# Key and value quantization of the second attention layer spread over three engines, with another order of the steps

## What was changed

In layer two ScalarE takes the keys out of PSUM with the scale and the bias in one operation, as it does for q. VectorE takes the values with one multiply and add, and does the clip and the rounding. GpSimd makes the two key copies and the store of the values, as an add of the negated zero point and a multiply. Three constants (`kbias`, `minus_z` and a rescaled `bv`) are made once. The values' projection moves from PSUM bank 7 to 6, after the reads of q and k there, and the output projection from 7 to 5. All four engines get a new order in their step; the turned output and the output projection come one step later, norms and gathers one step earlier.

```diff
+kbias = sb("kbias", [P, KD])
+minus_z = sb("minus_z", [P, 1])
...
-            if layer == 1 and has(s + 3):
-                seen(pool, a["var"], s + 3)
-                seen(pool, a["xn"], s + 1)
-                pool.tensor_tensor(rstd[:, 1 - b:2 - b], varp[:, 1 - b:2 - b], minus_half[:, 0:1], ALU.pow).then_inc(a["rstd"], 1)
-            if layer == 1 and has(s + 1):
...
-                seen(pool, a["xn"], s + 1)
-                pool.tensor_tensor(resid[:, s + 1], resid[:, s + 1], bproj[:], ALU.add).then_inc(a["biased"], 1)
...
-            if layer == 1 and has(s + 5):
...
-                seen(pool, y_added_all, s + 3)
...
+        def keys(s, b):
+            if has(s):
+                seen(pool, a["chain"], s, 2, 2)
+                seen(pool, a["s_psum"], s - 2)
+                k = kv[:, b, 0:D].rearrange("p (k n) -> p k n", k=KD)
+                for e in range(2):
+                    ins = pool.tensor_scalar(k_pair[:, b, :, e, :], k, minus_z[:, 0:1], half_s[:, e:e + 1], ALU.add, ALU.mult)
+                ins.then_inc(a["k"], 1)
...
+        def v_store(s, b):
+            if has(s):
+                seen(pool, a["chain"], s, 2, 2)
+                seen(pool, a["o_psum"], s - 2)
+                pool.wait_ge(space_set, 1)
+                v = kv[:, b, D:2 * D].rearrange("p (h n) -> p h n", n=DH)
+                pool.tensor_scalar(V[:, b, :, 0:DH], v, minus_z[:, 0:1], kvs[:, 0:1], ALU.add, ALU.mult).then_inc(a["v"], 1)
...
+        def gather_routed(s, b):
+            if has(s):
+                seen(pool, y_added_all, s - 2)
...
-                    pool.indirect_dma_start(yrow[:, 1 - b, c, :], None, placed_y,
-                                            bass.IndirectOffsetOnAxis(ap=place[:, s + 5, c:c + 1].bitcast(U32), axis=0))\
-                        .then_inc(y_gathered[1 - b], 16)
+                    pool.indirect_dma_start(yrow[:, b, c, :], None, placed_y,
+                                            bass.IndirectOffsetOnAxis(ap=place[:, s, c:c + 1].bitcast(U32), axis=0))\
+                        .then_inc(y_gathered[b], 16)
...
+        def norm_scale(s, b):
+            if has(s):
+                seen(pool, a["var"], s)
+                seen(pool, a["xn"], s - 2)
+                pool.tensor_tensor(rstd[:, b:b + 1], varp[:, b:b + 1], minus_half[:, 0:1], ALU.pow).then_inc(a["rstd"], 1)
...
+        def add_bias(s):
+            if has(s):
+                seen(pool, a["xn"], s)
+                pool.tensor_tensor(resid[:, s], resid[:, s], bproj[:], ALU.add).then_inc(a["biased"], 1)
...
+        def quant_step(s, b):
+            v_store(s, b)
+            gather_routed(s + 6, b)
+            keys(s + 1, 1 - b)
+            add_bias(s + 3)
+            norm_scale(s + 4, b)
...
-            skewed(pool, step, SEQ, 5, 0)
+            skewed(pool, quant_step, SEQ, 6, 0)
...
-                if layer == 0:
-                    seen(pe, a["oT"], s - 1)
-                else:
-                    seen(pe, a["resid"], s - 1)
-                    seen(pe, a["v_read"], s + 3)
+                seen(pe, a["oT"], s - 1)
...
         def x_turn(s):
...
-                seen(pe, a["q"], s - 1)
-                seen(pe, a["k_read"], s - 1)
+                seen(pe, a["v_read"], s - 1)
...
+                        if layer == 1 and r == 1:
+                            seen(pe, a["resid"], s - 3)
...
         def project_values(s):
...
-                seen(pe, a["oT"], s - 4)
-                seen(pe, a["v_read"], s - 1)
+                seen(pe, a["q"], s)
+                seen(pe, a["k_read"], s)
...
-                    mm = pe.matmul(PS[:, 7, 0:D], xT[:, k, :], wqkv[layer][:, k, 2 * D:3 * D],
+                    mm = pe.matmul(PS[:, 6, 0:D], xT[:, k, :], wqkv[layer][:, k, 2 * D:3 * D],
...
         def out_proj(s):
...
+                seen(pe, a["resid"], s - 1)
...
-                    seen(pe, a["resid"], s - 1)
...
-                    seen(pe, a["v_read"], s + 4)
+                    seen(pe, a["pT"], s + 2, 4, 4)
...
-                    mm = pe.matmul(PS[:, 7 - (layer == 0), 0:D], oT[:, k, :], wout[layer][:, k, :], start=(k == 0), stop=(k == KD - 1))
+                    mm = pe.matmul(PS[:, 6 - layer, 0:D], oT[:, k, :], wout[layer][:, k, :], start=(k == 0), stop=(k == KD - 1))
...
         def step(s, b):
...
+            on_turn(s - 3)
+            x_turn(s + 2)
+            p_turn(s - 1, 1 - b, 0)
...
-            x_turn(s + 2)
-            on_turn(s - 2)
+            p_turn(s - 1, 1 - b, 1)
...
+            pv(s - 1, 1 - b)
+            out_proj(s - 3)
...
-            p_turn(s - 1, 1 - b, 0)
-            p_turn(s - 1, 1 - b, 1)
-            out_proj(s - 2)
-            pv(s - 1, 1 - b)
...
-            skewed(pe, step, SEQ, 2, 2)
+            skewed(pe, step, SEQ, 2, 3)
...
+                    seen(act, a["v"], s - 2)
+                    for k in range(KD):
+                        ins = nc.scalar.activation(kv[:, b, k * P:(k + 1) * P], PS[:, 6, D + k * P:D + (k + 1) * P], ACT.Identity,
+                                                   bias=kbias[:, k:k + 1], scale=kvinv[:, 0:1])
+                    ins.then_inc(a["k_read"], 1)
...
         def step(s, b):
+            o_copy(s - 3)
...
-            o_copy(s - 2)
+            p_copy(s - 1, 1 - b)
...
-            p_copy(s - 1, 1 - b)
+            exps(s, b)
...
-            exps(s, b)
...
-            skewed(act, step, SEQ, 2, 2)
+            skewed(act, step, SEQ, 2, 3)
...
+    dve.tensor_scalar(kbias[:], bqk[:, KD:2 * KD], kvinv[:, 0:1], kvz[:, 0:1], ALU.mult, ALU.add)
+    dve.tensor_scalar(bv[:], bv[:], kvinv[:, 0:1], kvz[:, 0:1], ALU.mult, ALU.add)
+    dve.tensor_scalar(minus_z[:], kvz[:], -1.0, None, ALU.mult)
...
-            dve.wait_ge(space_set, 1)
...
         def o_norm(s):
...
-            if layer == 1:
-                seen(dve, a["stats"], s + 5)
...
-        def fake_quant(s, b):
...
-            if has(s):
-                seen(dve, a["qk_psum"], s)
-                seen(dve, a["q"], s)
-                for k in range(KD):
-                    ins = dve.tensor_scalar(kv[:, b, k * P:(k + 1) * P], PS[:, 6, D + k * P:D + (k + 1) * P],
-                                            bqk[:, KD + k:KD + k + 1], None, ALU.add)
-                ins.then_inc(a["k_read"], 1)
+        def values(s, b):
+            if has(s):
...
-                dve.tensor_tensor(kv[:, b, D:2 * D], PS[:, 7, 0:D], bv[:], ALU.add).then_inc(a["v_read"], 1)
...
-        def fake_quant_end(s, b):
-            if has(s):
-                t = kv[:, b, :]
+                seen(dve, a["v"], s - 2)
+                dve.scalar_tensor_tensor(kv[:, b, D:2 * D], PS[:, 6, 0:D], kvinv[:, 0:1], bv[:], ALU.mult, ALU.add)\
+                   .then_inc(a["v_read"], 1)
...
+        def clip(s, b):
+            if has(s):
...
-                dve.tensor_scalar(t, t, kvinv[:, 0:1], kvz[:, 0:1], ALU.mult, ALU.add).then_inc(a["chain"], 1)
-                seen(dve, a["chain"], s, 1, 3)
-                dve.tensor_scalar(t, t, 0.0, 255.0, ALU.max, ALU.min).then_inc(a["chain"], 1)
-                seen(dve, a["chain"], s, 2, 3)
-                dve.tensor_scalar(t, t, ROUND, -ROUND, ALU.add, ALU.add).then_inc(a["chain"], 1)
-                seen(dve, a["chain"], s, 3, 3)
-                seen(dve, a["s_psum"], s - 2)
-                k = kv[:, b, 0:D].rearrange("p (k n) -> p k n", k=KD)
-                for e in range(2):
-                    ins = dve.tensor_scalar(k_pair[:, b, :, e, :], k, kvz[:, 0:1], half_s[:, e:e + 1], ALU.subtract, ALU.mult)
-                ins.then_inc(a["k"], 1)
...
-        def v_store(s, b):
...
-            if has(s):
-                seen(dve, a["o_psum"], s - 2)
-                v = kv[:, b, D:2 * D].rearrange("p (h n) -> p h n", n=DH)
-                seen(dve, a["k"], s)
-                dve.tensor_scalar(V[:, b, :, 0:DH], v, kvz[:, 0:1], kvs[:, 0:1], ALU.subtract, ALU.mult).then_inc(a["v"], 1)
+                dve.tensor_scalar(kv[:, b, :], kv[:, b, :], 0.0, 255.0, ALU.max, ALU.min).then_inc(a["chain"], 1)
...
+        def to_integer(s, b):
+            if has(s):
+                seen(dve, a["chain"], s, 1, 2)
+                dve.tensor_scalar(kv[:, b, :], kv[:, b, :], ROUND, -ROUND, ALU.add, ALU.add).then_inc(a["chain"], 1)
...
-                dve.tensor_tensor(resid[:, s], resid[:, s], PS[:, 7 - (layer == 0), 0:D], ALU.add).then_inc(a["resid"], 1)
+                dve.tensor_tensor(resid[:, s], resid[:, s], PS[:, 6 - layer, 0:D], ALU.add).then_inc(a["resid"], 1)
...
         def step(s, b):
-            seen(dve, y_added_all, s + 3)
-            norm(s + 2, b)
-            moments(s + 3, 1 - b)
+            add(s - 4)
+            values(s + 1, 1 - b)
+            largest(s, b)
+            clip(s + 1, 1 - b)
+            shift(s, b)
+            to_integer(s + 1, 1 - b)
...
-            moments_end(s + 3, 1 - b)
-            largest(s, b)
-            fake_quant(s + 2, b)
-            shift(s, b)
-            fake_quant_end(s + 2, b)
```

(14 more changed lines are left out.)

## The program it belongs to

```python
qkv = lora_linear(layernorm(h), w_attn, b_attn, la_attn, lb_attn)   # 16 heads of 16
q, k, v = split(qkv, 3)
def fake_quant(x, scale, zero_point):
    q = clip(round(x / scale + zero_point), 0, 255)
    return (q - zero_point) * scale
k, v = fake_quant(k), fake_quant(v)
scores = q @ k.T / 4, causal
out = softmax(scores) @ v
h = h + lora_linear(out, w_proj, b_proj, la_proj, lb_proj)
```

## The kernel as it stood

| | |
|---|---|
| time, median of 3 runs | 1453.91 us (1450.76 to 1456.36) |
| time of the profiled execution, and its span | 1456.09 us, 1454.3 us |
| busy over the span: TensorE, VectorE, ScalarE, GpSimd | 87%, 63%, 42%, 23% |
| attention of layer one, 225 to 440 us: TensorE and VectorE busy, granted clock | 199.06 us, 185.64 us, 1.00 |
| attention of layer two, 893 to 1279 us: TensorE and VectorE busy | 319.92 us, 324.65 us |
| the same stretch: ScalarE and GpSimd busy, granted clock | 187.30 us, 90.37 us, 0.92 |
| GpSimd, scale and shift of 128x256 (L476); start of a gather (L437); power for the norm (L427); bias add (L431) | 0.550 us, 0.972 us, 0.565 us, 0.716 us each |

### Its profile

How to read it: one execution, slowest core, us unless ns; L and a number is a source line. 1 busy time by engine, 2 the same in 40 slices (tenths; PEclk the granted TensorE clock), 3 DMA queues, 4 the chain that set the end, 5 groups by cost and what they waited for, 6 DMA issues and landing times.

```text
span 1454.3 us, 25583 instructions
## 1 busy us (share of the span) xinstructions
PE 1258.0 (87%) x9539; PEld 877.2 (60%) x9554; DVE 914.2 (63%) x1782; ACT 615.2 (42%) x1084; POOL 337.5 (23%) x439
## 2 busy tenths in 40 slices
PE   7999948999989999989999965888888888867777
PEld 4466626777764565556666644666666666635554
DVE  1422127999975633333333336888888888769996
ACT  1222237888872111113333321444444454635444
POOL 1000022332300475000000013222222222045553
PEclk9999979999999999999999986999999999979999
DMA  7321299333300122012222221000000000000000
GB/s 252 114 101 66 101 335 353 93 102 100 96 16 2 55 105 73 1 32 88 88 88 88 88 68 30 23 23 23 23 23 23 23 23 16 2 4 26 30 27 33
DMA packets 64055, 103.83 MB, mean 71 GB/s; under 512 B 9088, under 2 KB 47664, under 8 KB 63424
## 3 DMA queue, kind: packets, MB, share of 16 engines
q1 hardware_dynamic: 50528, 58.14, 11.9%
q0 software_dynamic: 13408, 44.05, 9.5%
HBM read 60.22 MB, written 41.94 MB: 70 GB/s over the span
## 4 chain that ended last, share of the span: by engine, by line
PE 62%; DVE 19%; issue 8%; ACT 6%; DMA 3%; POOL 1%; DVEq 0%; POOLq 0%; SPq 0%; ACTq 0%
PE banks L866 9%; PE banks L805 7%; PE banks L710 6%; PE banks L876 4%; PE banks L531 4%; PE banks L540 4%; PE banks L821 4%; PE banks L702 3%; DVE fp L1604 2%; PE banks L731 2%; PE banks L744 2%; DMA record<-qkv_table,idx 2%; PE banks L557 2%; PE banks L661 2%; DVE resid L1361 2%
## 5 line engine op out<-in xcount | busy, mean ns | idle before, releaser
L1298 DVE TENSOR_REDUCE rmax<-banks 128x16 f32<-128x2048 f32 x64 | 146.3, 2286 | 50.4 <-PE banks L661 50.4
L702 PE MATMUL banks<-ident,prob 128*128 128x128 f32 x1024 | 139.7, 279 | 22.1 <-ACT prob L1001 18.3
L1001 ACT COPY prob<-banks 128x512 f32<-128x512 f32 x256 | 137.7, 591 | 41.5 <-PE banks L702 41.4
L1305 DVE TENSOR_TENSOR prob<-banks,rmax 128x2048 f32<-128x2048 f32 x64 | 146.3, 2287 | 1.2
L702 PEld LDWEIGHTS banks<-ident,prob 128*128 128x128 f32 x1024 | 112.3, 141 | 44.8 <-ACT prob L1001 32.7
L866 PE MATMUL banks<-w_sb,exT 128*128 x288 | 138.1, 602 | 0.3 <-issue 0.3
L437 POOL DMA_INDIRECT yrow<-placed_y,place x64 | 62.2, 972 | 309.8 <-DMA placed_y<-ey 294.6
L1023 ACT ACTIVATE prob<-prob 128x2048 f32<-128x2048 f32 x64 | 122.4, 1913 | 17.7 <-DVE prob L1305 17.7
L1539 DVE SCALAR_TENSOR_TENSOR eact<-etanh,banks 128x256 f32<-128x256 f32 x72 | 30.3, 421 | 136.3 <-ACT etanh L1112 136.3
L805 PE MATMUL banks<-mxT,w_sb 128*128 128x512 f32 x256 | 112.6, 593 | 0.8 <-ACT mxT L1071 0.8
L917 PE MATMUL banks<-wgu_q,fxT 128*128 128x512 bf16 x241 | 64.4, 390 | 34.8 <-DVE fp L1604 32.6
(11 more groups left out here) (201 smaller groups left out, 2439.2 us busy)
## 6 DMA issues: line engine op xcount, KB each, us to landing
placed_x<-zeros SPq DMA_DIRECT2D x8, 1152.0 KB, 14.2
ex<-placed_x SPq DMA_DIRECT2D x72, 128.0 KB, 2.1
placed_y<-ey SPq DMA_DIRECT2D x72, 128.0 KB, 1.7
qkv_table<-trec SPq DMA_DIRECT2D x16, 512.0 KB, 2.6
w_sb<-in_w SPq DMA_DIRECT2D x10, 512.0 KB, 11.2
wst<-in_w_gu POOLq DMA_DIRECT2D x4, 1024.0 KB, 6.8
out<-resid SPq DMA_DIRECT2D x32, 128.0 KB, 1.7
w_sb<-in_w SPq DMA_DIRECT2D x10, 256.0 KB, 11.1
```

The lines of the kernel that those rows point to most:

```text
L702: mm = pe.transpose(PS[:, 4 + r % 2, c * P:(c + 1) * P], prob[:, b, 4 * r + c, :], ident[:])
L1001: nc.scalar.copy(prob[:, b, 4 * r:4 * r + 4, :].rearrange("p a n -> p (a n)"), PS[:, 4 + r % 2, :]).then_inc(a["pT"], 1)
L1298: dve.tensor_reduce(rmax[:], sc, AX.X, ALU.max).then_inc(a["rmax"], 1)
L1305: dve.tensor_tensor(prob[:, b], sc, spread(rmax[:], P), ALU.subtract).then_inc(a["shifted"], 1)
```

## Expected

The prediction took TensorE to bound layer two's attention at 9.4 us a step after VectorE's 11.8 us: 32 x 2.4 = 77 us saved, about 8 us given back, 1454 - 69 = 1385 us. It predicted 1387 us, between 1368 and 1413.

## Timing with the edit

The kernel now needs 6.7% less time.

| | before | after |
|---|---|---|
| time, median | 1455.13 us (4 runs, 1450.76 to 1457.06) | 1357.55 us (4 runs, 1356.34 to 1359.85) |
| ratio to before | | 0.9335, 95% interval 0.9309 to 0.9361 |
| profiled execution: time, span | 1456.09 us, 1454.3 us | 1357.17 us, 1355.1 us |
| first and last row maxima of layer two's attention begin at | 894.3 and 1262.1 us | 891.0 and 1164.2 us |
| so one step there (a 31st of the distance) | 11.87 us | 8.81 us |

The spans differ by 99.2 us: 31 x 3.05 = 94.6 us in the steps, 3.3 us because the first scores come earlier, and 1.3 us behind the last ones. The change is faster than the range I gave.

A forecast was written before the change was run, and what follows sets the result against it.

The forecast's parts named there:

- The saving, 69 us in its sum: Whole kernel: 77 us saved in layer two's steps, about 8 us given back to fill and drain, 1454 - 69 = 1385 us.
- VectorE set the step, and loses about 3.6 us: Layer two's attention: VectorE's 11.8 us step loses key copies, bias, scale, store and a 1.3 us wait, leaving about 8.2 us.
- The clock comes back by itself: Layer two's TensorE, kept busy: projections of 3.38 us in some steps fall to 1.80 us; at clock 0.92, time near 1405.
- TensorE then takes over with 9.4 us a step: Layer two: layer one's 6.75 us plus q, k 1.80 and values 0.9, less 0.2, is 9.2; with waits 9.4 us.
- 77 us were expected: Layer two's attention: thirty-two steps, each 2.4 us shorter, save 77 us.
- The failing step: Layer one's 6.75 us between sequences' scores, taken as TensorE's chain hardly waiting, as the base of layer two's 9.2 us.
- A further 0.2 us was allowed for small waits: Layer two's step: small waits of 0.2 us on top of TensorE's 9.2 us, giving 9.4 us.
- A deeper order costs 8 us to fill and drain: Layer two's attention: one more step to fill and drain gives back about 8 us of the saving.
- The way to the slower side: Layer two: scores wait about 3 us for keys in GpSimd's queue, step 12.2 us, 1475 us; slower by over 0.5%: 0.03.

## Looking back

### Why the prediction was right in its direction and wrong in its size

The main cause of the gain: layer two's attention went from VectorE's queue, with a trip over TensorE and ScalarE inside it, to TensorE's bare work; 32 steps fell from 11.87 to 8.81 us, and the kernel from 1455.13 to 1357.55 us. The prediction named this mechanism and said 1387 us, 1368 to 1413 us. The saving, 69 us in its sum, was 99 us by the spans.

- **VectorE set the step, and loses about 3.6 us: right.** It was to be left with 8.2 us; the trace after has 8.31 us. With the key copies and the values' store put back on it alone, the step was 9.37 us and VectorE busy for 187.91 of 190 us.
- **The clock comes back by itself: right.** The prediction took the projection of q and k at 1.80 us in place of 3.38 us, with TensorE no longer standing between its parts. Before, the granted clock was 0.93 in the middle of this stage; after, it is 1.00. These are the stretches of two neighbouring projections of the kernel before (length, five busy times, granted clock, DMA share, GB/s):

```profile
1064.30:1066.10 1.80, 1.80 (x19) 1.80 (x18) 1.80 (x1) 0.37 (x1) 1.63 (x3) 1.00 0.00 0
1075.90:1079.10 3.20, 3.20 (x18) 3.20 (x18) 1.82 (x1) 0.37 (x1) 2.72 (x4) 0.55 0.10 28
```

The second ran nearly all at the lower level (1.2 GHz), behind gaps of 0.95 and 0.65 us, but the first, at the full 2.4 GHz, has gaps of 0.91 and 0.65 us before it. Filling these gaps of the old kernel with useless transposes gave 1.00 and took 0.59 us off each step, so this is a fifth of the 3.05 us. That TensorE must no longer stand still is not shown: with the new order and the old quantization it kept gaps of 0.65 and 0.74 us in each step, and the clock was 1.00 all the same. The Trainium skill, TensorE: Matmul & The Clock Gate, section "A second HAM failure mode: psum-queue depth-cycling", describes a matmul kernel whose frequent short idle times between groups make the clock swing; the trace of the kernel before agrees, with gaps below 1 us; the kernel with the new order alone had such gaps and no swing.
- **TensorE then takes over with 9.4 us a step: the mechanism right, the term too large by 0.6 us; the steps gave 94.6 us where 77 us were expected.** The failing step took layer one's 6.75 us from scores to scores as TensorE's own work, "hardly waiting". It was the period of a loop. TensorE's pieces in it come to 6.2 us only (the 8.83 us below, less 1.79, 0.86 and 0.22 us of pieces that only layer two has, with 0.45 us for layer one's four turned tiles, and 0.87 for 1.06 us in the output projection). Layer one's chain of waits, and below it TensorE's timeline, show what else is in it: the chain goes over ScalarE for 1.6 us, and TensorE waits 0.37 us ahead of the second half of the turned probabilities, which then take 1.14 us, against 0.95 us without a wait in layer two:

```profile
303.98 0.38 ACT qT L1008
304.36 0.73 ACT k_pair L1011 x2
305.09 0.48 ACT prob L1001
...
305.62 1.14 PE banks L702 x8
```

```profile
304.65 0.60 PE L645 MATMUL banks<-ident,oraw 128*128 128x128 f32 x4
305.62 1.14 PE L702 MATMUL banks<-ident,prob 128*128 128x128 f32 x8 [0.37 <-ACT prob L1001]
```

Layer two's sum by pieces is 1.79 + 1.01 + 1.06 + 0.86 + 0.34 + 0.92 + 0.37 + 0.22 + 0.87 + 0.44 + 0.95 = 8.83 us. A further 0.2 us was allowed for small waits; there are none. In the other direction the output projection takes 1.06 us, against 0.87 us in layer one. That the sum is the limit was tested: with the mask's matmuls left out, 0.34 us of it, the step fell by 0.17 us to 8.65 us and the kernel took 1352.45 us; the scores behind them became slower by 0.15 us.
- **A deeper order costs 8 us to fill and drain: wrong in sign.** The first row maxima began 3.3 us earlier and the end came 1.3 us sooner after the last ones. Of the 3.3 us, 0.8 us were there when the stage began, where VectorE clears the buffer of the stored values (863.9 us before, 863.1 us after). The other 2.5 us lie in the filling: from there to the first row maxima 30.4 us before and 27.9 us after, 27.3 us with the new order alone and 28.1 us with the new split alone. So either half shortens it; by which step was not tested. From 8 us lost to 4.6 us won is 12.6 us, and these and the 17.6 us of the steps are the 30 us that the prediction lacks.
- **The way to the slower side, 12.2 us a step with the keys waiting behind gather starts on GpSimd: did not come.** The keys are finished about 1 us before TensorE turns to the mask and the scores: GpSimd waits 2.9 us for the rounding, makes both copies in 1.2 us, and the other work follows behind them.

The new order of the steps and the new split of the quantization are both needed. The order alone (all quantization still on VectorE) took 1408.40 us, the split alone (old order and banks) 1390.67 us, against 1457.25 us before on that chip: 49 and 67 us, 115 us together, where both gave 98 us. In the steps it is 1.41 and 2.04 us against 3.05 us, 12 us too many in 31 steps. Either alone brought the clock to 1.00, so the 0.59 us a step that the clock gives back are counted twice in such a sum. That is 18 us, more than the overlap in the steps, so apart from the clock the two help each other. From the 11.27 us of the old kernel with its gaps filled, the order takes 0.81 us, the split 1.44 us and both 2.46 us, 0.2 us more than their sum. This is worked out from one trace of each kernel, not tested. Beyond the clock the order takes what is left of VectorE's wait in the one case (0.59 us, as the clock alone brings the 1.3 us down to that), and 1.0 us of TensorE's waits in the other.

### What to carry to other kernels

When work leaves the engine that sets a step, look for the next limit in the sum of the pieces of the next engine, each taken from a row at the clock that it will have. It holds only if the order leaves that engine no waits: here the old order added 1.0 us to it. A period borrowed from a similar stage carries that stage's waits with it. Look at the granted clock of the stage first: where it lies below 1.00, a change made for another reason can bring it back, and two changes that each do so do not add up.

### What the runs showed of the hardware

Changing the tiled shape costs TensorE time. The output projection right behind the 32-column products took 1.06 us, behind full-width ones in layer one 0.87 us, and the values' projection, of the same shape and behind full-width work, 0.86 us; the 32-row scores took 1.07 us right behind full-width work and 0.92 us behind the mask's 32-row matmuls. The Trainium skill, TensorEngine Tiling (Array Packing), section "Key Properties", says that a change of tiling mode drains TensorE; these rows agree, with 0.15 to 0.2 us for each.

VectorE and GpSimd held each other up where both read two tensors. These are the routed add of VectorE and the bias add of GpSimd, first after the change, then with the copies and the store back on VectorE:

```profile
1021.63 0.46 DVE L1373 SCALAR_TENSOR_TENSOR resid<-yrow,gate,resid 128x256 f32<-128x256 f32 x1
1021.69 0.99 POOL L461 TENSOR_TENSOR resid<-resid,bproj 128x256 f32<-128x256 f32 x1
```

```profile
1058.35 0.73 POOL L461 TENSOR_TENSOR resid<-resid,bproj 128x256 f32<-128x256 f32 x1 [5.06 <-DVE xn L1309]
1058.51 0.84 DVE L1388 SCALAR_TENSOR_TENSOR resid<-yrow,gate,resid 128x256 f32<-128x256 f32 x1
```

The one that began second took longer: GpSimd's add 0.99 us, against 0.716 us before, or VectorE's 0.84 us, against 0.46 us. The Trainium skill, SBUF — State Buffer, section "Who interferes with whom", says that a VectorE instruction with two inputs in SBUF contends with a GpSimd instruction that reads SBUF, and that the order of issue decides who waits; both pairs agree. The means say the same: GpSimd's add took 0.97 us after the change and 0.72 us before, VectorE's routed add 0.66 us in the kernel with the copies and the store back and 0.48 us before. In the changed kernel it cost nothing, as TensorE sets the step; in the other one VectorE sets it.
